# Cross-attention on eight cores: weight product first, statistics inside the next projection, last gamma and beta in PSUM

**Trace summary.** One profiled execution on the slowest core, in us unless ns is written; L12 is line 12 of the kernel. 1 busy time (PEld: TensorE's weight loads), 2 busy tenths in 40 slices (PEclk: granted clock), 3 DMA queues, 4 the chain that ended last, 5 costly groups with the idle time before them and its releaser, 6 DMA issues.

```text
span 132.7 us, 1653 instructions; the slowest of 8 cores (129.7 to 132.7 us)
## 1 busy us (share of the span) xinstructions
PE 119.0 (90%) x559; PEld 98.5 (74%) x559; DVE 92.0 (69%) x155; ACT 79.8 (60%) x160; POOL 57.3 (43%) x56
## 2 busy tenths in 40 slices
PE   6809999999999999998999999999999999999500
PEld 7707888888888787777888888888888888878500
DVE  0219978999999989996665742599944594224980
ACT  4035445998799799955239972392073973675610
POOL 2000000030868230389970332969559202875930
PEclk9995999999999999999999999999999999999995
DMA  5899999419998360000600000000002200021235
GB/s 110 94 291 335 297 313 361 177 30 333 207 212 245 96 232 5 0 0 0 200 37 0 0 5 0 0 0 2 0 5 79 79 0 0 0 83 75 79 113 124
DMA packets 5911, 14.00 MB, mean 106 GB/s; under 512 B 784, under 2 KB 1552, under 8 KB 5520
## 3 DMA queue, kind: packets, MB, share of 16 engines
q1 hardware_dynamic: 5760, 13.78, 35.7%
q10 hardware_dynamic: 144, 0.13, 0.6%
HBM read 11.81 MB, written 2.10 MB: 105 GB/s over the span
## 4 chain that ended last, share of the span: by engine, by line
PE 68%; DVE 15%; DMA 6%; issue 4%; ACT 3%; DVEq 1%; SPq 0%
PE bank L240 46%; PE bank L262 16%; DMA xT_in<-in_x_cols 6%; PE bank L330 3%; DVE kT_lo L702 2%; PE bank L295 2%; DVE cT_lo L652 2%; DVE qT_lo L702 2%; DVE q_raw L695 2%; DVE wv_lo L783 1%; ACT wv_hi L584 1%; DVE xT_in L772 1%; DVE q_squares L689 1%; DVE res_parts L829 1%; PE bank L303 1%
## 5 line engine op out<-in xcount | busy, mean ns | idle before, releaser
L930 POOL TENSOR_TENSOR q_squares<-q_squares 128x512 f32<-128x512 f32 x3 | 3.9, 1302 | 32.0 <-ACT q_squares L460 32.0
L479 ACT ACTIVATE probs<-bank,s_bias 128x512 f32<-128x512 f32 x8 | 5.5, 687 | 17.0 <-DVE s_bias L710 17.0
L240 PE MATMUL bank<-pT_hi,c_hi 128*128 128x512 f32 x36 | 14.5, 402 | 0.0
L240 PE MATMUL bank<-pT_hi,c_lo 128*128 128x512 f32 x36 | 14.1, 391 | 0.0
L240 PE MATMUL bank<-pT_lo,c_hi 128*128 128x512 f32 x36 | 14.0, 390 | 0.0
L240 PE MATMUL bank<-kT_hi,qT_hi 128*128 128x512 f32 x32 | 12.7, 398 | 0.0
L240 PE MATMUL bank<-kT_hi,qT_lo 128*128 128x512 f32 x32 | 12.5, 391 | 0.0
L240 PE MATMUL bank<-kT_lo,qT_hi 128*128 128x512 f32 x32 | 12.5, 389 | 0.0
L940 POOL TENSOR_TENSOR c_lo<-c_in,c_hi 128x384 fp32r<-128x384 f32 x8 | 10.0, 1280 | 1.3 <-ACT c_hi L443 1.3
L708 DVE TENSOR_REDUCE s_max<-bank 128x1 f32<-128x512 f32 x8 | 5.5, 686 | 5.9 <-PE bank L240 5.9
L930 POOL TENSOR_TENSOR k_squares<-k_squares 128x512 f32<-128x512 f32 x3 | 3.9, 1291 | 13.0 <-ACT k_squares L460 13.0
(11 more groups left out here) (146 smaller groups left out, 347.3 us busy)
## 6 DMA issues: line engine op xcount, KB each, us to landing
c_in<-in_ctx_rows SPq DMA_DIRECT2D x2, 768.0 KB, 6.7
q_raw<-in_w_text SPq DMA_DIRECT2D x4, 256.0 KB, 7.4
xT_in<-in_x_cols SPq DMA_DIRECT2D x4, 256.0 KB, 7.7
probs<-in_w_out SPq DMA_DIRECT2D x4, 256.0 KB, 9.6
xT_in<-in_x_cols SPq DMA_DIRECT2D x1, 1024.0 KB, 10.8
y<-in_x_rows SPq DMA_DIRECT2D x1, 1024.0 KB, 8.7
xT_in<-in_x_rows SPq DMA_DIRECT2D x1, 1024.0 KB, 5.4
out_rows<-y SPq DMA_DIRECT2D x4, 256.0 KB, 2.5
```

Source lines behind the costliest of these rows:

```text
L240: last = nc.tensor.matmul(psum, l, r, start=(k == 0 and n == 0), stop=(k == chunks - 1 and n == 2))
L479: nc.scalar.activation(probs[:, t, :], S[t][:, :], ACT.Exp, scale=SCALE, bias=s_bias[:, t:t + 1], accum_out=p_sum[:, t:t + 1]).then_inc(s_ ...
L930: nc.gpsimd.tensor_tensor(side.squares[:, 0, :], side.squares[:, 0, :], side.squares[:, c, :], ALU.add).then_inc(side.added, 1)
```

**Starting point.**

| what | value |
|---|---|
| time, median of 2 runs | 134.85 us (134.5 to 135.19) |
| profiled execution: its own time | 135.06 us |
| its span on the slowest core (129.7 to 132.7 over the cores) | 132.7 us |
| TensorE busy | 119.0 us (90%) |
| VectorE / ScalarE / GpSimd busy | 92.0 / 79.8 / 57.3 us |
| granted TensorE clock, 9 to 14 us of the span | 0.66 of 2.4 GHz; 1.00 from 14 to 126 us |
| VectorE busy, 20 to 30 us and 50 to 60 us | 9.58 and 10.00 of 10 us |

**Computes.**

```python
# x (16, 512, 512), ctx (16, 512, 384); hidden size 512
Q = layer_norm(x @ W_text + b_text, g1, beta1)
A = ctx @ W_audio + b_audio
K, V = layer_norm(A, g2, beta2), A
alpha = softmax(Q @ K.T / sqrt(512))
out = layer_norm((alpha @ V) @ W_out + b_out + x, g_out, beta_out)
```

**Patch.** The weight product runs first, and W_out's four chunks are issued by ScalarE while SyncE issues W_audio transposed, then audio, then text. Warm-up products fall from 11 to 9. Audio is projected before text; each side's `sum_squares` and `spread` stand between chunks or tiles of the next projection. The means of the audio weight come from ScalarE's accumulator instead of VectorE; several bias additions and all additions of squares are now VectorE's; x of batch 1 is loaded in four chunks, and the residual row's product moves into probs·ctx of batch 0. At the end gamma and beta are copied to PSUM banks S[0] and S[1], batch 1's outputs run tile by tile, and tile 1 is finished before the last tile.

```diff
-    WARM_UP = 11
+    WARM_UP = 9
@@ SyncE
+            for k in range(KH):
+                sp.dma_start(waT_in[:, k, :], w_audio_t[k * P:(k + 1) * P, :]).then_inc(s_waT_in[k], DMA)
+            for inp, src, w, w_src, landed, w_landed, chunks in (
+                    (cT_in, ctx_cols, wa_in, w_audio, s_cT0, s_wa, KD), (xT_in, x_cols, wt_in, w_text, s_xT0, s_wt, KH)):
...
+            for c in range(KH):
+                sp.wait_ge(s_xTlo, c + 1)
+                sp.dma_start(xT_in[:, c, :], x_cols[1, :, c * L:(c + 1) * L]).then_inc(s_xT1[c], DMA)
@@ TensorE
-            project_as_cut(text, s_xThi, s_xTlo, s_wthi, s_wtlo, lambda k: k == 2 and sum_biases())
-            pe.wait_ge(s_bmean, 1)
-            project_as_cut(audio, s_cThi, s_cTlo, s_wahi, s_walo)
-            pe.wait_ge(text.biased, KD)
-            wv_chunk(0)
+            wv_product()
+            project_as_cut(audio, s_cThi, s_cTlo, s_wahi, s_walo,
+                           between=lambda k, n: (k, n) == (1, 1) and sum_biases())
+            def audio_statistics(k, n):
+                if (k, n) == (2, 0):
+                    sum_squares(audio, 0)
+                elif (k, n) == (3, 0):
+                    pe.wait_ge(s_ident, 1)
+                    spread(audio, 0)
+
+            project_as_cut(text, s_xThi, s_xTlo, s_wthi, s_wtlo, wv_bank_evicted, audio_statistics)
+            pe.wait_ge(audio.biased, 1)
+            project1(text, 0, s_xTlo1, lo_last=True)
+            pe.wait_ge(audio.biased, 2)
+            project1(text, 1, s_xTlo1)
             sum_squares(text, 0)
...
+            project1(text, 2, s_xTlo1, ks=range(2))
             spread(text, 0)
...
+            project1(text, 2, s_xTlo1, ks=range(2, KH))
+            pe.wait_ge(audio.normed, KH)
+            project1(text, 3, s_xTlo1)
+            for t in range(T):
+                scores(0, t)
             for c in range(KH):
...
+                project1(audio, c, s_cTlo1)
+                if c == 0:
+                    sum_squares(text, 1)
+                elif c == 1:
+                    spread(text, 1)
                     transpose_probs(0)
...
-            first_outputs(1)
-            output(1, 2)
+            for t in range(T - 1):
+                output(1, t)
@@ ScalarE
+            def rows_to_psum():
+
+                act.wait_ge(s_rows, 3 * DMA)
+                for i, row in enumerate((go_row, be_row)):
+                    act.wait_ge(s_pclo, done(1, KD, i))
+                    nc.scalar.activation(S[i][:, :], row[:, :], ACT.Copy).then_inc(s_rows_psum, 1)
...
+            for k in range(KH):
+                act.dma_start(wo_in[:, k, :], w_out[k * P:(k + 1) * P, :]).then_inc(s_wo_in[k], DMA)
@@ VectorE
             def scale_last(n, half):
                 dve.wait_ge(s_y_last, n + 1)
-                nc.vector.tensor_tensor(y_scaled[:, T - 1, half], y_of[1][:, T - 1, half], go_row[:, half],
+                nc.vector.tensor_tensor(y_scaled[:, T - 1, half], y_of[1][:, T - 1, half], go_psum[:, half],
                                         ALU.mult).then_inc(s_yg_last, 1)
...
+            first_text_lo(0)
+            dve.wait_ge(s_bcent, 2)
+            for c in range(1, KH):
+                add_bias0(audio, c)
+            first_text_lo(1)
+            for c in range(1, KH):
+                add_square(audio, 0, c)
+            first_text_lo(2)
+            first_text_lo(3)
...
             output_rows(1, 0)
             output_rows(1, 1)
+            dve.wait_ge(s_rows_psum, 2)
+            finish1_whole(0)
             output_rows(1, 2)
-            finish1_whole(0)
+            finish1_whole(1)
             output_rows_last(0, LEFT, R[3])
             scale_last(0, LEFT)
             output_rows_last(1, RIGHT, S[3])
             scale_last(1, RIGHT)
-            finish1_whole(1)
             finish1_whole(2)
@@ GpSimd
             scale1(1)
             rstd1(1)
+            scale1(2)
             rstd1(2)
-            scale1(2)
             rstd1(T - 1)
```

More of the change, by code:

```diff
@@ L200, in _ @@
-            sp.wait_ge(s_xTlo, KH)
-            sp.dma_start(xT_in[:, :, :], x_cols[1, :, :].rearrange("p (c l) -> p c l", c=KH)).then_inc(s_xT1, DMA)
+                if inp is cT_in:
+                    sp.dma_start(cols[:, :, :], vectors.rearrange("p (v c) -> p v c", v=6)).then_inc(s_cols, DMA)
+            for row, v in ((res_row, b_out), (go_row, g_out), (be_row, beta_out)):
+                sp.dma_start(row[:, :], v.rearrange("(a h) -> a h", a=1).partition_broadcast(P)).then_inc(s_rows, DMA)
@@ L204, in _ @@
             sp.dma_start(y0[:, :, :], x_rows[0, :, :].rearrange("p (t h) -> p t h", t=T)).then_inc(s_x_in[0], DMA)
[L205 to L210, removed]
+            sp.wait_ge(s_xTlo1, KH)
@@ L246, in tile, with project_as_cut @@
                 return lambda k: three(left_hi[:, k, cols_t], left_lo[:, k, cols_t], right_hi[:, k, :], right_lo[:, k, :])
-            def project_as_cut(side, in_hi_made, in_lo_made, w_hi_made, w_lo_made, before_second_pass=lambda k: None):
+            def project_as_cut(side, in_hi_made, in_lo_made, w_hi_made, w_lo_made, bank_free=lambda c: None,
+                               between=lambda k, n: None):
                 for k in range(side.chunks):
@@ L257, in project_as_cut @@
                             pe.wait_ge(w_lo_made, k + 1)
-                        if n == 1:
-                            before_second_pass(k)
+                        between(k, n)
                         for c in range(KH):
+                            if k == 0 and n == 0:
+                                bank_free(c)
                             l, r = tile(c, side.w_hi, side.w_lo, side.in_hi, side.in_lo)(k)[n]
@@ L263, in project_as_cut @@
                                                     stop=(k == side.chunks - 1 and n == 2))
-                            if k == side.chunks - 1 and n == 2:
+                            if n == 2 and k == side.chunks - 1:
                                 last.then_inc(side.product_made, 1)
+                            elif n == 2 and c == KH - 1:
+                                last.then_inc(side.chunk_used, 1)
             def project1(side, c, in_lo_made, lo_last=False, ks=None):
-                in_lo = lambda k: pe.wait_ge(in_lo_made, done(1, side.chunks, k))
+                in_lo = lambda k: pe.wait_ge(in_lo_made, k + 1)
                 of = tile(c, side.w_hi, side.w_lo, side.in_hi, side.in_lo)
@@ L294, in sum_squares @@
                 for t in range(T):
-                    last = nc.tensor.matmul(side.stat[:, t:t + 1], side.squares[:, 0, t * P:(t + 1) * P], ones[:, 0:1],
+                    last = nc.tensor.matmul(side.stats[b][:, t:t + 1], side.squares[:, 0, t * P:(t + 1) * P], ones[:, 0:1],
                                             start=True, stop=True)
@@ L302, in spread, with wv_product @@
                 for t in range(T):
-                    last = nc.tensor.transpose(side.stat[:, t * P:(t + 1) * P],
+                    last = nc.tensor.transpose(side.stats[b][:, t * P:(t + 1) * P],
                                                side.rstd[:, t:t + 1].broadcast_to([P, P]), ident[:, :])
                 last.then_inc(side.spread, 1)
[L307 to L311, removed]
+            def wv_product():
+                for k in range(KH):
+                    for n in range(3):
+                        if n == 0:
+                            pe.wait_ge(s_waThi, k + 1)
+                            pe.wait_ge(s_wohi, k + 1)
+                        elif n == 1:
+                            pe.wait_ge(s_wolo, k + 1)
+                        else:
+                            pe.wait_ge(s_waTlo, k + 1)
+                        for i in range(KD):
+                            l, r = tile(i, waT_hi, waT_lo, wo_hi, wo_lo)(k)[n]
+                            last = nc.tensor.matmul(S[i][:, :], l, r, start=(k == 0 and n == 0),
+                                                    stop=(k == KH - 1 and n == 2))
+                            if k == KH - 1 and n == 2:
+                                last.then_inc(s_wvmm, 1)
             def scores(b, t):
@@ L316, in chunk @@
                     pe.wait_ge(text.lo_made, done(b, KH, k))
-                if b == 0 and t < KD:
-                    pe.wait_ge(s_wvlo, t + 1)
-                elif b == 1 and t < KD:
+                if b == 1 and t < KD:
                     pe.wait_ge(s_pclo, done(0, KD, t))
-                else:
-                    pe.wait_ge(audio.normed, done(b, KH, KH - 1))
+                elif t == KD:
+                    pe.wait_ge((text, audio)[b].normed, done(b, KH, KH - 1))
                 passes(S[t][:, :], KH, s_smm, tile(t, qT_hi, qT_lo, kT_hi, kT_lo), range(KH),
@@ L347, in output, with residual_row @@
                        lambda k: pe.wait_ge(s_pclo, done(b, KD, k)))
+            def residual_row():
+                pe.wait_ge(s_ones_r, 1)
+                pe.wait_ge(s_resphi, 1)
+                pe.wait_ge(audio.biased, 2 * KH)
```

(191 more changed lines are left out.)

231 lines of the change are left out of this document (97 added, 134 removed).

**Estimate beforehand.** The prediction took TensorE to bound the kernel, busy for 119.0 of 132.7 us. Start, middle and tail gains gave 134.85 - 0.8 - 0.2 - 1.2 = 132.65 us, called 132.7 us, range 130.3 to 135.2.

**After the run.** The edit cost 3.4% of the run time.

| | before | after |
|---|---|---|
| time, median | 134.53 us (10 runs) | 139.28 us (12 runs) |
| ratio of after to before | | 1.034, 95% interval 1.0296 to 1.0383 |
| profiled execution: its own time, longest span of a core | 135.06, 132.7 us | 138.26, 135.9 us |
| spans of the eight cores | 129.7 to 132.7 us | 131.0 to 135.9 us |

The device time is 2.4 us above the longest span in both.

The account below looks back on a forecast made before the run.

Parts of the forecast that it names:

- the start: Before TensorE's first real product: smaller first pair (448 against 512 KB), two queues, no row mean; 0.8 us gained.
- the tail: Behind the last product: gamma and beta in PSUM, tile 1 finished earlier, last tile's rstd the limit; 1.2 us gained.
- The middle: TensorE's waits between start and end: one 0.7 us wait goes, 0.5 us allowed for new ones; net 0.2 us gained.
- new waits: Tight places in the middle, such as audio squares due 24 products into the text projection; 0.5 us allowed.
- The half-speed stretch: Behind TensorE's start: claimed to stay, since the engine still idles before its first product.
- one old wait: TensorE's wait of 0.7 us for batch 1's text squares: should go, the sums standing behind 12 more products.
- price of 0.23 us a product: TensorE's time per product, from its last 72 products in 16.59 us, used to count the middle's tight places.
- The way to the other side: VectorE falls behind at hand-overs to projections and scores(0, 0): five 1 us waits, about 137.7 us; slower by over 2%: 0.12.

**Why the prediction was wrong.**

The prediction was 132.7 us, slightly faster, from three gains; measured was 139.28 us, 3.4% slower (interval 1.0296 to 1.0383) and outside its range. Two of the gains, at the start and in the tail, were there and larger than said. The middle failed: 0.2 us net gained there was the forecast, with 0.5 us for new waits, and the new waits and the stages that they stretch cost several times that.

**Main cause.** Two steps of in-order programs were put where TensorE has to wait for them, and moving just these two took the kernel from 139.28 us to 135.02 us, a ratio of 1.0013 (0.9976 to 1.0049) to the kernel before.

1. *GpSimd's residual additions to batch 1's x, beside the rests (`_lo`) of batch 1's K.* The residual row moved into probs·ctx, so these additions now run while VectorE cuts K: three of four rests took 1.8 to 1.9 us instead of 0.75, all four 5.92 us, scores of batch 1 took 15.11 us instead of 13.00 and the outputs ahead 4.73 instead of 4.20. With the additions moved behind the next small step of GpSimd alone, the rests took 2.73 us, the stages 12.99 and 4.19 us, and the kernel 135.2 to 137.9 us (three runs); on top of the other repair the move was worth 2.1%. The Trainium skill, in "SBUF — State Buffer", section "Who interferes with whom", says that a VectorE instruction with two SBUF inputs contends with a GpSimd one that reads SBUF, and that one with at most one such input, outside the 2-port modes, doesn't. By that rule, the trace agrees: the rests (both tensor inputs in SBUF) went from 0.75 to 1.8 us beside the additions, while the norm steps with one input in PSUM stayed at 0.74 us beside them. The contention is not the whole of it: before, three of the rests lay beside GpSimd's work too (1.03, 1.50 and 1.50 us), but they began 2.7 us earlier behind the start of probs·ctx, the deviation being spread 2.1 us earlier, and TensorE never waited. Putting back TensorE's order of the statistics, with the additions left in place, gained nothing that shows (ratio 1.0306, 1.0238 to 1.0374); but it didn't make the rests begin earlier, so the share of the late start is open.
2. *The bias mean behind a weight chunk.* VectorE makes the mean of text weight chunk 3 ahead of the bias mean. The chunk landed at 27.1 us on the slowest core, so TensorE idled 4.1 us for a 0.15 us operation and then ran at a granted clock of 0.52. Moving the means of chunks 2 and 3 behind the bias mean alone gave 138.11 us, a ratio of 1.0225 (1.017 to 1.028), a gain of 1.0 to 1.5 us. The wait was gone on every core, but 0.9 us for the audio squares, which one of the means now delays, came in its place.

**The start, forecast as 0.8 us gained.** Mis-sized: the first product stood at 5.54 instead of 7.50 us at the median, 5.3 instead of 10.0 on the profiled cores. The forecast went by 448 instead of 512 KB and two queues. The first pair had landed at 3.9 to 5.6 us on the eight cores, before at 4.3 to 8.6 us: the late cores gained most. But the gain isn't in the result. From the first product to scores(0, 0) the median core took 47.55 us instead of 44.40, and the slowest began those scores at 56.3 instead of 53.9 us. With both repairs this stretch still takes 48.48 us, TensorE waits 2.4 to 3.9 us in it on each core (before, none on four cores and 1.4 to 3.1 us on the others), and the kernel stays 2.3 us above the forecast. One thing that the new order changed can be read in the traces. The last of three groups of first loads lands at much the same time, at 22.5 to 25.8 us before and 23.1 to 27.8 us after. Before, it was the weight product's, and TensorE came to it 2.9 to 8.1 us behind its last landing. Now it is text, and TensorE comes to it at 22.8 to 25.2 us, 5.0 us ahead of the last landing on the slowest core. So work that had slack for its loads lost it. How the 4 us split between loads and VectorE's own work is open.

**The half-speed stretch, forecast to stay.** It went on the slowest core and stayed on two: the granted clock was 1.00 from 9 to 14 us there, 0.66 before; the warm-up ends at 5.2 us there and the products follow at once. On cores 5 and 7, idle for 1.4 and 1.2 us before the first product, the products stood 0.43 us apart until 10.1 us, as on four cores before. The clock fell later instead, on the three cores that waited for the bias mean.

**The middle, forecast as 0.2 us net gained.** This is the step that failed. The one old wait, 0.7 us for the text squares of batch 1, did go, and its stage fell from 23.33 to 22.39 us; the sums stand behind 33 more products than before, not 12 as the prediction counted. But the 0.5 us allowed for new waits stood against 4.1 + 0.9 us in the text projection, 0.3 us for the text squares of batch 0, and 2.1 + 0.5 us around scores of batch 1. The price of 0.23 us a product was right; what wasn't counted was, for each VectorE step that TensorE needs, what stands ahead of it in VectorE's program and what that waits for, and which GpSimd work runs beside it. Both can be read in the new kernel without a run: `text_mean(3)`, with its wait for a load, stands above `b_mean` in VectorE's program, and the residual row's product behind the first probs·ctx tile in TensorE's.

**The way to the other side, forecast as five waits of 1 us and 137.7 us.** Right in kind, that TensorE would wait on VectorE at the hand-overs, but told as VectorE being full (it was busy for 9.3 to 10.0 of each 10 us from 20 to 60 us, a little less than the 96 to 100% that the prediction read). In after it wasn't full where it mattered: between 23 and 28 us on the slowest core VectorE was busy for 2.07 of 5 us. It was blocked on a landing, and later slowed by GpSimd.

**The tail, forecast as 1.2 us gained.** Right in mechanism, including that the last tile's rstd becomes the limit, and undersized: 2.2 us from the last product to the end of the span (8.18 to 5.99 us), of which 0.3 us goes back in the products ahead. The scaling of the right half fell from 1.17 to 0.42 us, but GpSimd's scaling no longer lay beside it, so the part of gamma in PSUM in this isn't shown.

**Single profiles.** The slowest spans of the two profiled executions differ by 3.2 us, the medians of the runs by 4.75 us: the profiled execution of after, at 138.26 us, was its fastest run. In the profiles of before, of after, and with the additions moved alone, the slowest core is the one with the longest wait that goes back to a landing (4.0, 4.1 and 4.4 us). That after, which has less slack for its loads, therefore spreads more (spans of the cores 4.9 us apart against 3.0) is argued and not shown.

**What to carry to other kernels.**

When an order of work changes, walk each in-order engine's program and ask of every step that the bottleneck needs: what stands ahead of it, and is any of that waiting for a load? A small result that gates a bank belongs ahead of everything that waits for data it doesn't need, and what is moved behind it may delay the next: here a wait of 4.1 us went and 1.0 to 1.5 us were gained. When work moves in time on GpSimd, look at which VectorE steps with two SBUF inputs it will then lie beside, and put it beside steps that read PSUM, or where nobody waits. And an earlier start is worth only what the loads and the feeding engines behind it can follow.

**What the hardware showed that was not expected.**

- The first pair of factors had landed at 3.9 to 5.6 us on the eight cores when SyncE issued 192 KB chunks of one factor and ScalarE the 256 KB chunks of the other; with both tensors of the pair issued by SyncE, 512 KB, at 4.3 to 8.6 us. Which of the two differences did it wasn't tried, and the fastest cores hardly differ.
- The same program got 222 GB/s on one core and 297 GB/s on another between 14 and 23 us, and the last text chunk's mean started at 27.1 and at 22.6 us.
- VectorE's rests and GpSimd's additions, both with two inputs in SBUF, took turns where they met: three rests started 1.8 and 1.7 us apart and took 1.76 to 1.87 us, the additions beside them 1.30 to 1.74 us, where alone they took 0.75 and 1.29 us. Neither is starved, but the faster one loses more than half its speed.
